# Modulated attention: q and k as two float32r parts in 48 rows, the scores of two heads in row halves

**Trace summary.** How to read it: one execution, slowest core, us unless ns; L and a number is a source line. 1 busy time by engine, 2 the same in 40 slices (tenths; PEclk the granted TensorE clock), 3 DMA queues, 4 the chain that set the end, 5 groups by cost and what they waited for, 6 DMA issues and landing times. The chain is left out here.

```text
span 3729.7 us, 58940 instructions
## 1 busy us (share of the span) xinstructions
PE 3346.2 (90%) x20514; PEld 1760.2 (47%) x20514; DVE 2468.7 (66%) x4221; ACT 1691.2 (45%) x2668; POOL 1557.3 (42%) x1396
## 2 busy tenths in 40 slices
PE   8989999999999998999869956868788997999995
PEld 3322222222333353333445546624465466888884
DVE  3679999996666426666552267987786844565664
ACT  2247777776444433444313344511464213444444
POOL 3232222222788704888526614144463332333231
PEclk9989999999999999999979976789899998999997
DMA  7832222222012062112332251355553113443433
GB/s 200 232 114 69 78 72 66 66 66 71 25 46 81 15 217 85 47 52 65 113 121 86 86 163 51 126 156 109 148 175 109 46 35 111 115 124 104 127 100 102
DMA packets 314143, 370.62 MB, mean 99 GB/s; under 512 B 56435, under 2 KB 244869, under 8 KB 312901
## 3 DMA queue, kind: packets, MB, share of 16 engines
q1 hardware_dynamic: 268436, 304.79, 25.9%
q0 software_dynamic: 34592, 54.08, 7.1%
q10 hardware_dynamic: 10896, 8.92, 0.8%
HBM read 227.76 MB, written 127.27 MB: 95 GB/s over the span
## 5 line engine op out<-in xcount | busy, mean ns | idle before, releaser
L719 DVE TENSOR_REDUCE heads_mx<-modulated_ring 128x1 f32<-128x512 f32 x976 | 627.9, 683 | 36.8 <-PE modulated_ring L636 30.8
L709 ACT ACTIVATE modulated_probs<-modulated_scores 128x1024 f32<-128x1024 f32 x512 | 496.0, 1021 | 143.3 <-PE modulated_scores L657 143.2
L1181 POOL TENSOR_TENSOR causal_total<-causal_total,causal_probs 128x1024 f32<-128x1024 f32 x96 | 227.2, 2367 | 59.2 <-ACT causal_probs L1088 51.7
L1181 POOL TENSOR_TENSOR meta_total<-meta_total,meta_probs 128x1024 f32<-128x1024 f32 x96 | 227.2, 2367 | 58.9 <-ACT meta_probs L1088 51.4
L3547 POOL DMA_INDIRECT scratch_acc<-expert_y,expert_idx x64 | 100.7, 1574 | 356.5 <-DVE expert_y L3679 335.6
L3588 PE MATMUL expert_bank<-expert_x_high,expert_w_high 128*128 128x512 f32 x512 | 203.5, 398 | 27.0 <-ACT expert_w_high L3613 22.6
L1110 DVE TENSOR_REDUCE meta_mx<-meta_maxima 128x2 f32<-128x1024 f32 x120 | 146.9, 1224 | 117.6 <-PE meta_maxima L975 117.0
L1110 DVE TENSOR_REDUCE causal_mx<-causal_maxima 128x2 f32<-128x1024 f32 x120 | 146.9, 1224 | 117.2 <-PE causal_maxima L975 116.6
L3588 PE MATMUL expert_bank<-expert_x_high,expert_w_low 128*128 128x512 f32 x512 | 200.3, 391 | 0.0
L3588 PE MATMUL expert_bank<-expert_x_low,expert_w_high 128*128 128x512 f32 x512 | 200.2, 391 | 0.0
L1088 ACT ACTIVATE causal_probs<-causal_scores 128x1024 f32<-128x1024 f32 x128 | 131.1, 1024 | 144.0 <-PE causal_scores L1001 141.0
(11 more groups left out here) (588 smaller groups left out, 7904.7 us busy)
## 6 DMA issues: line engine op xcount, KB each, us to landing
scratch_v<-proj_v SPq DMA_DIRECT2D x8, 1024.0 KB, 6.6
ahead_ctx<-scratch_ctx SPq DMA_DIRECT2D x16, 512.0 KB, 5.5
scratch_M<-steps_snap SPq DMA_DIRECT2D x16, 512.0 KB, 3.1
chunk_raw_v<-scratch_v SPq DMA_DIRECT2D x64, 128.0 KB, 2.8
chunk_mem<-scratch_M SPq DMA_DIRECT2D x32, 256.0 KB, 2.9
first_wgu<-x_WgT SPq DMA_DIRECT2D x8, 1024.0 KB, 4.8
first_wgu<-x_WuT SPq DMA_DIRECT2D x8, 1024.0 KB, 6.9
first_wd<-x_WdT SPq DMA_DIRECT2D x8, 1024.0 KB, 5.3
```

The lines of the kernel that those rows point to most:

```text
L709: nc.scalar.activation(probs[u % NPROBS][i][:], sc[i][:], ACT.Exp, scale=SCALE).then_inc(s_exp, 1)
L719: V.tensor_reduce(mx[h % 2][:, x // 2, 1 - j % 2, j // 2, x % 2:x % 2 + 1], ring[bank_of["max", 4 * m + j]][:], AX.X, ALU.max).then_inc(s_ ...
L1181: G.tensor_tensor(total[g % 2][:], total[g % 2][:], probs[u % NPROBS][:], ALU.add).then_inc(s_add, 1)
```

**Old kernel.**

| | before |
|---|---|
| median of 3 runs | 3725.25 us (3723.02 to 3734.49) |
| profiled execution, its own time | 3731.53 us |
| its span | 3729.7 us |
| PE busy in the span | 3346.2 us (90%) |
| DVE busy | 2468.7 us (66%) |
| ACT busy | 1691.2 us (45%) |
| DVE maxima of the modulated attention (L719), 976 reductions | 627.9 us |
| ACT exponentials of the modulated attention (L709), 512 | 496.0 us |

**Reference program.**

```python
# _L0_attn_ref: b, s, h = 4, 1024, 256; NH = 16 heads of HD = 16
q = (hidden_states @ Wq + bq).reshape(b, s, NH, HD).transpose(0, 2, 1, 3)
k = (hidden_states @ Wk + bk).reshape(b, s, NH, HD).transpose(0, 2, 1, 3)
v = (hidden_states @ Wv + bv).reshape(b, s, NH, HD).transpose(0, 2, 1, 3)
scores = jnp.einsum('bhqd,bhkd->bhqk', q, k) / jnp.sqrt(HD)
mod = jax.nn.sigmoid(hidden_states @ cg_W + cg_b + (cons_vec @ am_W + am_b))
scores = scores * mod.transpose(0, 2, 1)[..., None]
probs = jax.nn.softmax(scores, axis=-1)
ctx = jnp.einsum('bhqk,bhkd->bhqd', probs, v)
```

**Patch.** q and k are split into two float32r parts instead of three bfloat16 parts, so a head needs three products of parts in 48 rows, and 16 rows more carry the maximum. Two heads then lie in the two halves of the 128 rows; each score matmul takes 64 rows, each maxima matmul 48. In a unit the product with v now comes first, and the four maxima and four score matmuls follow together. A group is loaded with 13 DMAs instead of 25, the constant rows of the second and third slot of k are copied by DMA, and the splitting takes fewer operations in the projection.

```diff
-        PARTS = {"q": 3, "k": 3}
+        PARTS = ("q", "k")
...
-        part = {x: st.sb(x + "_part", [P, KD, n, CH], BF16) for x, n in PARTS.items()}
-        rest = {x: [st.sb(f"{x}_rest{m}", [P, CH]) for m in range(KD)] for x in PARTS}
+        part = {x: st.sb(x + "_part", [P, KD, 2, CH], F32R) for x in PARTS}
...
-                    nc.tensor.matmul(ring[j][:], first["q"][head_rows(j), head_place(j), t * P:(t + 1) * P],
-                                           first["k"][head_rows(j), head_place(j), keys * CH:(keys + 1) * CH], start=True, stop=True).then_inc(s_max, 1)
+                    nc.tensor.matmul(ring[j][:], first["q"][product_rows(j), j // 2, t * P:(t + 1) * P],
+                                           first["k"][product_rows(j), j // 2, keys * CH:(keys + 1) * CH], start=True, stop=True).then_inc(s_max, 1)
...
                     mm.wait(act, ("k", c, m))
-                    if c:
-                        dve_s.wait(act, ("k_rest", c - 1, m))
-                    act_s.done(nc.scalar.activation(full["k"][:, m, :], bank_of(("k", c, m))[:], ACT.Identity, bias=bias["k"][:, m:m + 1]), ("k", c, m))
-                    act_s.wait(act, ("k", c, m))
                     if c and m == 0:
                         stored["k"].wait(act, c - 1)
-                    act_s.done(nc.scalar.activation(part["k"][:, m, 0, :], full["k"][:, m, :], ACT.Copy), ("k_high", c, m))
+                    act_s.done(nc.scalar.activation(part["k"][:, m, 0, :], bank_of(("k", c, m))[:], ACT.Identity, bias=bias["k"][:, m:m + 1]), ("k_high", c, m))
...
-            def split(kind, c):
+            def lower_parts(c):
                 for m in range(KD):
-                    act_s.wait(dve, (kind + "_high", c, m))
-                    if c:
-                        dve_s.wait(dve, (kind + "_low", c - 1, m))
-                    dve_s.done(V.tensor_tensor(rest[kind][m][:], full[kind][:, m, :], part[kind][:, m, 0, :], ALU.subtract), (kind + "_rest", c, m))
+                    act_s.wait(dve, ("q_high", c, m))
+                    if c and m == 0:
+                        stored["q"].wait(dve, c - 1)
+                    dve_s.done(V.tensor_tensor(part["q"][:, m, 1, :], q_full[:, m, :], part["q"][:, m, 0, :].bitcast(F32), ALU.subtract), ("q_low", c, m))
                 for m in range(KD):
+                    act_s.wait(dve, ("k_high", c, m))
                     if c and m == 0:
-                        stored[kind].wait(dve, c - 1)
-                    dve_s.wait(dve, (kind + "_rest", c, m))
-                    dve_s.done(V.tensor_copy(part[kind][:, m, 1, :], rest[kind][m][:]), (kind + "_middle", c, m))
-                for m in range(KD):
-                    dve_s.wait(dve, (kind + "_middle", c, m))
-                    dve_s.done(V.tensor_tensor(part[kind][:, m, 2, :], rest[kind][m][:], part[kind][:, m, 1, :], ALU.subtract), (kind + "_low", c, m))
+                        stored["k"].wait(dve, c - 1)
+                    dve_s.done(V.scalar_tensor_tensor(part["k"][:, m, 1, :], bank_of(("k", c, m))[:], bias["k"][:, m:m + 1], part["k"][:, m, 0, :].bitcast(F32),
+                                                      ALU.add, ALU.subtract), ("k", c, m))
...
-            for e, r in ((1, slice(32, 64)), (0, slice(96, 128))):
-                pool.dma_start(first["q"][r, 2 * e:2 * e + 2, 0:CH], place_first[r, :].unsqueeze(1).broadcast_to([32, 2, CH])).then_inc(s_placed, 16)
+            for r in SHIFT_ROWS:
+                pool.dma_start(first["q"][r, :, 0:CH].bitcast(F32), place_first[r, :].bitcast(F32).unsqueeze(1).broadcast_to([16, 2, CH])).then_inc(s_placed, 16)
...
+SHIFT_ROWS = (slice(48, 64), slice(112, 128))
+product_rows = lambda j: slice(64 * (j % 2), 64 * (j % 2) + 48)
...
 def fill_shift_rows(nc, pool, keys, made):
 
     n = 0
-    for e, r in ((0, slice(96, 128)), (1, slice(32, 64))):
-        rows_ = keys[r, 2 * e:2 * e + 2, :]
+    for r in (slice(32, 64), slice(96, 128)):
+        rows_ = keys[r, :, :].bitcast(F32)
         nc.gpsimd.memset(rows_, 1.0).then_inc(made, 1)
         pool.wait_ge(made, n + 1)
-        nc.gpsimd.affine_select(out=rows_, in_=rows_, compare_op=ALU.is_ge, fill=0.0, base=0, pattern=[[-2, 2], [0, T]], channel_multiplier=1).then_inc(made, 1)
+        nc.gpsimd.affine_select(out=keys[r, :, :], in_=rows_, compare_op=ALU.is_ge, fill=0.0, base=-16, pattern=[[-2, 2], [0, T]], channel_multiplier=1).then_inc(made, 1)
         pool.wait_ge(made, n + 2)
-        nc.gpsimd.affine_select(out=rows_, in_=rows_, compare_op=ALU.is_ge, fill=0.0, base=1, pattern=[[2, 2], [0, T]], channel_multiplier=-1).then_inc(made, 1)
+        nc.gpsimd.affine_select(out=keys[r, :, :], in_=rows_, compare_op=ALU.is_ge, fill=0.0, base=17, pattern=[[2, 2], [0, T]], channel_multiplier=-1).then_inc(made, 1)
         n += 3
         pool.wait_ge(made, n)
 
 
-QUERY_PARTS, KEY_PARTS = (0, 1, 2, 0, 1, 0), (0, 0, 0, 1, 1, 2)
+QUERY_PARTS, KEY_PARTS, HEAD_LOADS = (0, 1, 0), (0, 0, 1), 13
 
 
 def load_heads(eng, to, parts, numbers, g, sem):
 
     for e in range(2):
-        rows_at = (0, 16, 32, 48, 64, 80) if e == 0 else (64, 80, 96, 112, 0, 16)
-        for at, n in zip(rows_at, numbers):
-            heads = parts[n, g * 64:(g + 1) * 64, :].rearrange("(jj e r) n -> e r jj n", e=2, r=HD16)[e]
-            eng.dma_start(to[at:at + HD16, 2 * e:2 * e + 2, :], heads).then_inc(sem, 16)
+        for n, x in enumerate(numbers):
+            at = 64 * e + HD16 * n
+            eng.dma_start(to[at:at + HD16, :, :].bitcast(F32), parts[x, g * 64:(g + 1) * 64, :].rearrange("(jj e r) n -> e r jj n", e=2, r=HD16)[e]).then_inc(sem, 16)
...
-        qs = [here["q"]] + [st.sb(f"q{s}", [P, Q, T], BF16) for s in range(1, SLOTS)]
-        ks = [here["k"]] + [st.sb(f"k{s}", [P, Q, T], BF16) for s in range(1, SLOTS)]
+        qs = [here["q"]] + [st.sb(f"q{s}", [P, 2, T], F32R) for s in range(1, SLOTS)]
+        ks = [here["k"]] + [st.sb(f"k{s}", [P, 2, T], F32R) for s in range(1, SLOTS)]
...
         for u in range(UNITS):
+            users += [("turn", turns[u])] if u in turns else []
             users += [("max", 4 * (u + AHEAD) + x) for x in range(4)] * (u + AHEAD < UNITS)
-            users += [("turn", turns[u])] if u in turns else []
...
             for g in range(1, SLOTS):
                 load(g)
+                for r in SHIFT_ROWS:
+                    sp.dma_start(ks[g][r].bitcast(F32), ks[0][r].bitcast(F32)).then_inc(s_const[g], 16)
...
-                    nc.tensor.matmul(ring[bank_of["max", 4 * m + j]][:], qs[s][first(j), place(j), t * P:(t + 1) * P],
-                                     ks[s][first(j), place(j), keys * CH:(keys + 1) * CH], start=True, stop=True).then_inc(s_max, 1)
+                    nc.tensor.matmul(ring[bank_of["max", 4 * m + j]][:], qs[s][product_rows(j), j // 2, t * P:(t + 1) * P],
+                                     ks[s][product_rows(j), j // 2, keys * CH:(keys + 1) * CH], start=True, stop=True).then_inc(s_max, 1)
...
                 for x in range(2):
-                    o = place(2 * i + x)
-                    last = nc.tensor.matmul(sc[i][:, x, :], ks[s][:, o, t * P:(t + 1) * P], qs[s][:, o, half * CH:(half + 1) * CH], start=True, stop=True)
+                    r = slice(64 * x, 64 * x + 64)
+                    last = nc.tensor.matmul(sc[i][:, x, :], ks[s][r, i, t * P:(t + 1) * P], qs[s][r, i, half * CH:(half + 1) * CH], start=True, stop=True)
                 last.then_inc(s_sc, 1)
...
             for u in range(UNITS):
+                if u >= LAG:
+                    values(u - LAG)
+                if u in turns:
+                    turn_shift(turns[u])
                 if u + AHEAD < UNITS:
                     maxima(u + AHEAD, 0)
-                if u >= LAG:
-                    values(u - LAG)
+                for i in range(2):
+                    scores(u, i)
                 if u + AHEAD < UNITS:
                     maxima(u + AHEAD, 1)
-                if u in turns:
-                    turn_shift(turns[u])
-                for i in range(2):
-                    scores(u, i)
...
             place_shift(1)
             pool.wait_ge(s_made, 1)
-            projected(pool)
-            for s in range(1, SLOTS):
-                fill_shift_rows(nc, pool, ks[s], s_const[s])
...
-    scr = {n + "_part": d(n + "_part", (c, *by_head), BF16) for n, c in (("q", 3), ("k", 3))}
+    scr = {n + "_part": d(n + "_part", (2, *by_head)) for n in ("q", "k")}
```

More of the change, by code:

```diff
@@ L225, in project_hidden @@
         mod = [st.sb(f"mod{j}", [P, KD, CH]) for j in range(2)]
-        full = {x: st.sb(x + "_full", [P, KD, CH]) for x in PARTS}
+        q_full = st.sb("q_full", [P, KD, CH])
         whole = {x: [st.sb(f"{x}_whole{j}", [P, KD, CH]) for j in range(2)] for x in WHOLE}
-        part = {x: st.sb(x + "_part", [P, KD, n, CH], BF16) for x, n in PARTS.items()}
-        rest = {x: [st.sb(f"{x}_rest{m}", [P, CH]) for m in range(KD)] for x in PARTS}
```

(51 more changed lines are left out.)

**Forecast.** The prediction took VectorE and TensorE to bound each other in the modulated attention and TensorE to limit the projection. Savings of 10 + 6 + 4 = 20 us from 3725 gave 3705 us, 8 times in 10 between 3685 and 3735.

**After the run.** The edit cost 1.2% of the run time.

| | before | after |
|---|---|---|
| median | 3729.51 us (3723.02 to 3734.49, 4 runs) | 3775.9 us (3763.94 to 3779.64, 4 runs) |
| ratio | | 1.0117, 95% interval 1.0098 to 1.0135 |
| profiled span | 3729.7 us | 3762.1 us |
| turned maxima of the modulated attention, first to last (30 halves) | 242.2 to 888.3 us | 232.4 to 919.7 us |

The kernel became 1.2% slower, where 0.5% faster was forecast. The last row places the loss: between the first and the last turned shift, 30 halves apart, the attention took 646.1 us before and 687.3 us after, 21.54 and 22.91 us a half. What lies ahead of it got 9.8 us shorter, and what lies behind took 2841.4 and 2842.4 us. So 41.2 us were lost in the attention's regular work. The profiled execution of the changed kernel (3763.94 us) is the quickest of its four, 12 us under their median, so the spans differ by less than the medians do.

What follows compares the result with a forecast made beforehand.

Steps and rivals of the forecast that it cites:

- of the attention I can win only VectorE's waiting in steady work: Modulated attention: reductions stay as they are, so only VectorE's waiting, 22.8 us less 7, can be won; 10 us taken.
- 7 us for the first group change: Modulated attention: part of VectorE's 22.8 us of waiting put at the first group change and subtracted as not steady work.
- VectorE's limit: Modulated attention: VectorE's reductions take 0.644 us apiece, 2.57 us a unit, from 572.1 us for 889.
- The load that the first change of group waits for: First group change in the attention: 13 DMAs instead of 25 bring the load some 6 us forward, saving 6 us.
- The projection: 4 us forecast: Projection, TensorE the limit: half the DMA issues and one operation fewer on ScalarE cut its 6.0 us wait, saving 4 us.
- The rival: Attention scores: float32r row halves don't overlap, a unit takes about 2.9 us, giving 3775 us; slower by over 0.3%: 0.15.
- The price of 0.19 us for each product: Attention unit on TensorE: eight row-half products at 0.19 us, from a 188 ns float32r weight load, make 1.5 us.

**Why the prediction was wrong.**

The prediction was 3705 us with a range of 3685 to 3735; the changed kernel takes 3775.9 us against 3729.51.

**The main cause.** VectorE's reductions of the maxima set the attention's pace, and the change fed them later, though it took TensorE less time. The largest part is the maxima in float32r: TensorE waits for a bank of the ring of three, loads weights (0.18 us instead of 0.09), runs the last maxima matmul, then the values (1.0 us), then the next unit's maxima, and VectorE stands without a filled bank for 0.22 us in every unit. That is 2.70 us a unit; with the maxima alone read as bfloat16 it was 2.51 us, and a half of eight units without a wait for laid rows fell from 22.60 to 21.13 us (21.35 in the kernel before). Next come the turn, put ahead of the maxima, where TensorE waited 16.7 us for the shift, and the laid rows of q (the turned shift, which a DMA brings), for which the scores waited 12.9 us behind loads issued in half as many DMAs.

The three don't simply add up. Undoing one at a time gave 3749.81 us (order), 3759.31 us (maxima in bfloat16) and 3759.29 us (24 small loads a group), each beside some 3732 us of the kernel before: 0.5%, 0.6% and 0.7% above it instead of 1.2%. So in the time the order alone gave the most; the maxima gave less there than in a half, because the waits for laid rows grew to 33.2 us in the shorter units. Undoing the maxima and the order together gave 3741.48 us, and undoing all three 3707.37 us, 0.7% below the kernel before. How much of float32r's cost is the weight load and how much the matmul stays open, and no run had more banks in the ring.

**The step that failed: "of the attention I can win only VectorE's waiting in steady work".** This was to bring 10 of the 20 us forecast. I compared sums, TensorE's work in a unit against VectorE's 2.57 us, and took the smaller sum for enough. I didn't walk the round from a freed bank to the next maxima, in which TensorE's waiting, its weight load and the values stand in series. TensorE's work did shrink, the four scores from 1.04 to 0.64 us, and VectorE's waiting for maxima rose from 30.8 to 88.2 us over the whole attention. The 10 us also rest on a misreading: I took 7 us for the first group change off the 22.8 us that VectorE waited from 240 us on, but that wait was over at 235 us and isn't among them.

**VectorE's limit was mis-sized.** I divided its busy time by the count and got 0.644 us a reduction, 2.57 us a unit. Fed without a gap it did 21 reductions in 13.06 us, 0.62 us each, and units of 2.51 us. In the kernel before, with TensorE busy 99 of every 100 us, TensorE's 2.61 us a unit was the limit. There was 0.1 us a unit to win, and with all three causes away the attention took 25.5 us less in 30 halves, more than the 10 us I allowed.

**The load that the first change of group waits for: 6 us forecast, nothing won.** Fewer DMAs were to bring it forward. Issuing k, q and v took 6.0 instead of 12.1 us, but the load was there 17.1 us after its first DMA instead of 16.9, and the group's first maxima started 21.0 us behind the attention's first instead of 20.8. TensorE's wait fell from 6.6 to 4.9 us only because TensorE came to it later, 16.1 instead of 14.2 us behind the attention's first maxima. In these 17 us the packets of the loads' queue took 99.6% of the DMA engines' time, 55.2% before, at 2.54 and 2.49 MB: the second group's loads and the copies of k's constant rows, which the change adds, are issued behind the first group's and were on their way as well. With 24 loads of 64 KB instead of 12 of 128 KB the group's first maxima again started 20.8 us behind the attention's first, with 58.1%.

I hadn't asked what else moves on those engines. Between 300 and 800 us q's loads went from 2.3 to 7.7 us to landing and v's from 4.2 to 10.7 (medians), and the rows of the shift from 1.9 to 2.4 us up to 4.7 to 5.6. With the 24 small loads, the same bytes, those rows were back at 2.6 to 3.3 us and no score waited for them. In the Trainium skill, "DMA: Bandwidth & Descriptors" says under "Queues, rings and completion order" that each DMA engine takes turns among the queues that have work for it, a packet at a time. By that rule a fuller load queue slows the laid rows on the other queue; the trace agrees, with 4.7 us against 1.9.

**The projection: 4 us forecast, from a shorter wait for k.** That wait, 6.0 us, went, and the profiled executions show the attention's first maxima at 206.6 instead of 214.0 us. But these starts differ from run to run: in the six kernels with the new projection they lie between 206.6 and 212.1 us (mean 209.2), in the two with the old one at 210.6 and 214.0 (mean 212.3), and in two of the six TensorE waited 5.6 and 6.2 us for VectorE's parts of q instead. So the step was right in kind, with some 3 us seen, and its size isn't settled.

**The rival.** Row halves that don't overlap were priced at 3775 us, the time that came, but that isn't what happened: four scores in row halves took 0.64 us. The price of 0.19 us for each product, one weight load after another, was wrong too: the four loads of the scores took 0.43 us together. Nor do the rival's terms give its 2.9 us a unit: eight products of 0.21 us and 1.07 us of values are 2.75 us, and with each load in series 4.3 us. That its time was met is a coincidence.

**What to carry to other kernels.**

When an engine is fed through a few banks, follow one bank through its round (freed, weights loaded, written, whatever stands next in the same queue, the next bank) and compare it with the work that must cover it; totals by engine don't show it. An operand type can cost more in the latency of such a round than it saves in the engine's total: here the scores took 0.40 us less in a unit, and the unit grew by 0.09 us. Halving the number of DMAs of a load can delay what else lands on the DMA engines, here from 1.9 to 4.7 us: look for the small transfer on the critical path before making loads larger.

**What the runs showed of the hardware.**

- A weight load of 128 columns took 183 to 186 ns on average in float32r (in 48 or 64 rows, the changed kernel from 300 to 800 us) and 92 to 98 ns in bfloat16 (in 64 or 128 rows, the kernel before from 240 to 840 us). In the Trainium skill, "TensorE: Matmul & The Clock Gate" states under "Weight-path perf modes — Fast Weight Load (FWL) and DoubleRow" that fast loads apply to 128 weights of a type that isn't FP32, measured at about twice the speed. The trace has that factor of two, with float32r on the slow side.
- Every second 16-bit element of a float32r tile, read as bfloat16, served TensorE nearly as fast as a dense tile: a maxima matmul was recorded at 397 ns (48 rows), against 386 ns from a dense bfloat16 tile (64 rows) and 493 ns in float32r (48 rows).
- With a group's q and k in 12 DMAs of 128 KB, and in 24 of 64 KB with the same bytes and rows, the packets of the queue that carries these loads took 33.9% and 27.2% of the DMA engines' time between 300 and 800 us, for 25.84 and 26.00 MB.
